# Second attention: eight of a unit's 64 products for maxima copied out of PSUM by ScalarE and folded by GpSimd

### What is the reference?

```python
def _L1_attn_ref(x, q_w1, q_b1, q_w2, q_b2, k_w1, ..., proj_w, proj_b):
    DIM = 128
    HEADS = 16
    HIDDEN = 512

    def _mlp(x, w1, b1, w2, b2):
        h = jax.nn.gelu(x @ w1 + b1, approximate=False)
        return h @ w2 + b2
    Bx, Nx, C = x.shape
    hd = C // HEADS
    scale = hd ** (-0.5)
    q = split_heads(_mlp(x, q_w1, q_b1, q_w2, q_b2))
    k = split_heads(_mlp(x, k_w1, k_b1, k_w2, k_b2))
    v = split_heads(_mlp(x, v_w1, v_b1, v_w2, v_b2))
    attn = jnp.einsum('bhqd,bhkd->bhqk', q, k) * scale
    attn = jax.nn.softmax(attn, axis=-1)
    out = jnp.einsum('bhqk,bhkd->bhqd', attn, v)
    out = out.transpose(0, 2, 1, 3).reshape(Bx, Nx, C)
    return out @ proj_w + proj_b
```

### What was edited?

Items 0, 2, 12, 14, 32, 34, 44 and 46 of each unit are no longer reduced by VectorE from PSUM. ScalarE copies each of them (128x512, float32) into half of one of four SBUF buffers CB. For each pair of copies (items i and i + 2, which are the two key halves of the same queries and head) GpSimd takes the elementwise maximum by a subtraction, a clamp at zero and an addition, first of the two copies (512 wide) and then of the two halves of that result (256 wide). VectorE reduces the remaining 128x256 at item i + 16. The bank of a copied item is free once ScalarE has copied it; the allocation of banks counts this in. Columns i + 2 of the maxima are set once to a very low constant, so that the joining of the maxima stays as it was.

```diff
+COPIED = (0, 12, 32, 44)
+SHORT = {begin + 16: begin for begin in COPIED}
...
+        CB = [moe_w[:, i * 2 * BLK:(i + 1) * 2 * BLK] for i in range(len(COPIED))]
...
+        def copied_at(i):
+
+            return i // 32 * 2 + (i % 32 > 10) if i in COPIED or i - 2 in COPIED else None
...
             def take(key):
-                which = min((w for w in MAXBANKS if frees[w] is not None), key=lambda w: frees[w])
-                fill[key], bank_of[key], free[key], frees[which] = len(fill), which, frees[which], None
+                which = min(MAXBANKS, key=lambda w: frees[w])
+                bank_of[key], free[key] = which, frees[which][1:]
+                fill[key] = len(fill)
 
             def give(key):
                 read[key] = len(read)
-                frees[bank_of[key]] = read[key] + 1
+                if key in bank_of:
+                    frees[bank_of[key]] = (len(fill), "d_maxread", read[key] + 1)
 
             def item(u, i):
                 take((u, i))
-                give((u, i))
+                if copied_at(i) is None:
+                    give((u, i))
+                else:
+                    copy[u, i] = len(copy)
+                    frees[bank_of[u, i]] = (len(fill), "d_copied", copy[u, i] + 1)
+                if i in SHORT:
+                    give(("short", u, SHORT[i]))
...
+            for begin in COPIED:
+                last = pool.memset(m_2[:, begin + 2:begin + 3], GONE)
...
-            for pair in range(2):
-                maximum_parts(0, pair)
+            def fold(u, begin):
+
+                j = u * len(COPIED) + COPIED.index(begin)
+                cb = CB[j % len(COPIED)]
+                pool.wait_ge(M["d_copied"], COPY[u, begin + 2] + 1)
+                for level in range(2):
+                    w = BLK >> level
+                    a, z = cb[:, 0:w], cb[:, BLK:BLK + w] if level == 0 else cb[:, w:2 * w]
+                    done = j * 6 + level * 3
+                    pool.tensor_tensor(a, a, z, ALU.subtract).then_inc(M["d_folded"], 1)
+                    pool.wait_ge(M["d_folded"], done + 1)
+                    pool.tensor_scalar(a, a, 0.0, None, ALU.max).then_inc(M["d_folded"], 1)
+                    pool.wait_ge(M["d_folded"], done + 2)
+                    pool.tensor_tensor(a, a, z, ALU.add).then_inc(M["d_folded"], 1)
+                    if level == 0:
+                        pool.wait_ge(M["d_folded"], done + 3)
+
+            fold(0, COPIED[0])
+            fold(0, COPIED[1])
+            maximum_parts(0, 0)
+            fold(0, COPIED[2])
+            fold(0, COPIED[3])
+            maximum_parts(0, 1)
+            fold(1, COPIED[0])
+            fold(1, COPIED[1])
             for u in range(1, UNITS):
                 if u >= 2:
                     stage_values(u // NG, u % NG)
-                for pair in range(2):
-                    maximum_parts(u, pair)
+                maximum_parts(u, 0)
+                fold(u, COPIED[2])
+                fold(u, COPIED[3])
+                maximum_parts(u, 1)
+                if u + 1 < UNITS:
+                    fold(u + 1, COPIED[0])
+                    fold(u + 1, COPIED[1])
...
+            def copy_item(u, i):
+                if copied_at(i) is None:
+                    return
+                act.wait_ge(M["d_maxfill"], FILL[u, i] + 1)
+                if u and i in COPIED:
+                    act.wait_ge(M["d_maxread"], READ["short", u - 1, i] + 1)
+                half = (i not in COPIED) * BLK
+                act.activation(CB[copied_at(i)][:, half:half + BLK], bank(BANK[u, i]), ACT.Copy).then_inc(M["d_copied"], 1)
+
             def exp_unit(u):
                 nxt = u < UNITS - 1
                 for s in range(STEPS):
+                    if item_at(u, s, 0):
+                        copy_item(*item_at(u, s, 0))
...
+            for i in range(UNIT_MAX):
+                copy_item(0, i)
             for pair in range(2):
                 max_row(0, 0, pair)
+            for i in range(AHEAD):
+                copy_item(1, i)
             for u in range(UNITS):
...
-                if FREE[u, i]:
-                    pe.wait_ge(M["d_maxread"], FREE[u, i])
+                read_by, count = FREE[u, i]
+                if count:
+                    pe.wait_ge(M[read_by], count)
...
             def reduce_item(u, i):
-                dve.wait_ge(M["d_maxfill"], FILL[u, i] + 1)
-                dve.tensor_reduce(m_2[:, i:i + 1], bank(BANK[u, i]), AX_X, ALU.max).then_inc(M["d_maxread"], 1)
+                if copied_at(i) is None:
+                    dve.wait_ge(M["d_maxfill"], FILL[u, i] + 1)
+                    dve.tensor_reduce(m_2[:, i:i + 1], bank(BANK[u, i]), AX_X, ALU.max).then_inc(M["d_maxread"], 1)
+                if i in SHORT:
+                    begin = SHORT[i]
+                    dve.wait_ge(M["d_folded"], 6 * (u * len(COPIED) + COPIED.index(begin) + 1))
+                    dve.tensor_reduce(m_2[:, begin:begin + 1], CB[copied_at(begin)][:, 0:BLK // 2], AX_X, ALU.max)\
+                       .then_inc(M["d_maxread"], 1)
```

More of the change, by code:

```diff
@@ L260, in adaln_two_layers @@
             ld_x ld_cond ld_l0 ld_moe ld_l1 ld_ffn
-            filled_sb ident_made band_made sel_made tri_made
+            filled_sb ident_made band_made sel_made
             rows_made ks_made
@@ L269, in adaln_two_layers @@
             c_vturned c_v9 d_vunit
-            d_maxfill d_maxread d_nmax d_nstep d_nm3 d_fill d_read d_pv d_osb d_orec
+            d_maxfill d_maxread d_copied d_folded d_nmax d_nstep d_nm3 d_fill d_read d_pv d_osb d_orec
             mod_rows_mm mod_rows filled
@@ L311, in item_at @@
             return (v, i) if v < UNITS else None
+        def copied_at(i):
+            return i // 32 * 2 + (i % 32 > 10) if i in COPIED or i - 2 in COPIED else None
         def count_banks():
-            fill, read, bank_of, free = {}, {}, {}, {}
-            frees = {which: 0 for which in MAXBANKS}
+            fill, read, bank_of, free, copy = {}, {}, {}, {}, {}
+            frees = {which: (0, "d_maxread", 0) for which in MAXBANKS}
             def take(key):
-                which = min((w for w in MAXBANKS if frees[w] is not None), key=lambda w: frees[w])
-                fill[key], bank_of[key], free[key], frees[which] = len(fill), which, frees[which], None
+                which = min(MAXBANKS, key=lambda w: frees[w])
+                bank_of[key], free[key] = which, frees[which][1:]
+                fill[key] = len(fill)
             def give(key):
                 read[key] = len(read)
-                frees[bank_of[key]] = read[key] + 1
+                if key in bank_of:
+                    frees[bank_of[key]] = (len(fill), "d_maxread", read[key] + 1)
             def item(u, i):
                 take((u, i))
-                give((u, i))
+                if copied_at(i) is None:
[5 more added lines that the diff above has]
+                    give(("short", u, SHORT[i]))
             def sums(u, qh):
@@ L347, in count_banks @@
             sums(UNITS - 1, 1)
-            return fill, read, bank_of, free
-        FILL, READ, BANK, FREE = count_banks()
+            return fill, read, bank_of, free, copy
+        FILL, READ, BANK, FREE, COPY = count_banks()
         block = ctx.enter_context(nc.Block())
@@ L484, in _ @@
             pool.affine_select(out=before[:, :], in_=before[:, :], compare_op=ALU.is_ge, fill=0.0, base=-1,
-                               pattern=[[1, P]], channel_multiplier=-1).then_inc(M["tri_made"], 1)
+                               pattern=[[1, P]], channel_multiplier=-1).then_inc(M["sel_made"], 1)
             def inverse_root(key, it, n):
@@ L1185, in sums_turn @@
                 pe.wait_ge(M["d_osb"], u * 2 + qh + 1)
-                pe.wait_ge(M["d_maxread"], FREE["sums", u, qh])
+                read_by, count = FREE["sums", u, qh]
+                pe.wait_ge(M[read_by], count)
                 turn(BANK["sums", u, qh], o_sb, KT, "d_maxfill")
@@ L1273, in ranks @@
                 last.then_inc(M["g_rank"], 1)
-            pe.wait_ge(M["tri_made"], 1)
+            pe.wait_ge(M["sel_made"], 4)
             turn_rows(0)
```

### What does the profiler show before the change?

How to read it: one execution, slowest core, us unless ns; L and a number is a source line. 1 busy time by engine, 2 the same in 40 slices (tenths; PEclk the granted TensorE clock), 3 DMA queues, 4 the chain that set the end, 5 groups by cost and what they waited for, 6 DMA issues and landing times.

```text
span 1677.5 us, 22693 instructions
## 1 busy us (share of the span) xinstructions
PE 1440.7 (86%) x7356; PEld 616.1 (37%) x7356; DVE 1067.9 (64%) x2627; ACT 955.0 (57%) x1264; POOL 323.3 (19%) x455
## 2 busy tenths in 40 slices
PE   4776499999979997999999999999999986409992
PEld 2555255555546662122222222222222224306661
DVE  3432566655533325899999999999999706513334
ACT  1342377666644441188777777787778883204551
POOL 4001100000044431000000000000000003753552
PEclk9996599999989997599999999999999997559996
DMA  9920000000003325000000000000000010123425
GB/s 290 191 61 1 0 1 1 1 1 1 1 12 82 88 82 114 0 20 20 20 19 17 13 21 17 17 17 19 20 20 1 2 51 12 50 84 85 109 55 168
DMA packets 67565, 74.78 MB, mean 45 GB/s; under 512 B 8272, under 2 KB 54385, under 8 KB 67071
## 3 DMA queue, kind: packets, MB, share of 16 engines
q1 hardware_dynamic: 63103, 65.39, 14.5%
q0 software_dynamic: 4352, 8.02, 1.6%
HBM read 37.38 MB, written 36.75 MB: 44 GB/s over the span
## 4 chain that ended last, share of the span: by engine, by line
PE 54%; DVE 28%; issue 8%; POOL 4%; ACT 3%; DMA 2%; SPq 0%; DVEq 0%; POOLq 0%; ACTq 0%
DVE m L1703 22%; PE banks L1180 7%; PE banks L1137 6%; PE banks L1023 6%; PE banks L1091 5%; PE banks L1315 4%; PE banks L1323 3%; PE banks L890 3%; PE banks L891 3%; PE banks L892 3%; POOL slot_rows L619 3%; PE banks L884 3%; PE banks L1166 2%; PE banks L908 2%; PE banks L1046 1%
## 5 line engine op out<-in xcount | busy, mean ns | idle before, releaser
L1703 DVE TENSOR_REDUCE m<-banks 128x1 f32<-128x512 f32 x1024 | 633.7, 682 | 34.9 <-PE banks L1137 34.9
L802 ACT ACTIVATE shared<-banks 128x1024 f32<-128x1024 f32 x512 | 498.3, 1022 | 134.9 <-PE banks L1166 134.9
L1137 PE MATMUL banks<-shared 48*128 48x512 bf16 x1024 | 355.4, 403 | 26.9 <-DMA shared<-k_parts 10.0
L1166 PE MATMUL banks<-shared 51*128 51x512 bf16 x1024 | 277.7, 384 | 4.4 <-ACT shared L802 3.5
L1180 PE MATMUL banks<-shared,v_unit 128*9 128x512 f32 x2048 | 268.6, 596 | 0.9 <-ACT shared L802 0.5
L1137 PEld LDWEIGHTS banks<-shared 48*128 48x128 bf16 x1024 | 78.7, 94 | 430.5 <-DVE m L1703 383.1
L1581 DVE TENSOR_TENSOR shared<-shared,banks 128x512 f32<-128x512 f32 x128 | 87.9, 687 | 94.4 <-ACT shared L731 76.0
L1023 PE MATMUL banks<-shared,moe_w 128*128 128x512 f32 x288 | 146.7, 592 | 0.0
L722 ACT ACTIVATE shared<-banks 128x512 f32<-128x512 f32 x144 | 85.8, 596 | 89.2 <-PE banks L892 89.2
L872 ACT ACTIVATE shared<-banks,ffn_b 128x360 f32<-128x360 f32 x96 | 53.8, 560 | 108.4 <-PE banks L1315 107.4
L890 PE MATMUL banks<-part,up_lo 128*128 128x512 f32 x144 | 106.1, 737 | 0.0
(11 more groups left out here) (253 smaller groups left out, 1899.5 us busy)
## 6 DMA issues: line engine op xcount, KB each, us to landing
slot_rows<-far_row SPq DMA_DIRECT2D x1, 8910.0 KB, 64.9
shared<-slot_rows SPq DMA_DIRECT2D x16, 556.9 KB, 6.5
q_parts<-shared SPq DMA_DIRECT2D x48, 128.0 KB, 2.3
k_parts<-shared SPq DMA_DIRECT2D x48, 128.0 KB, 2.3
shared<-q_parts SPq DMA_DIRECT2D x64, 96.0 KB, 2.6
shared<-k_parts SPq DMA_DIRECT2D x64, 96.0 KB, 2.7
token_rows<-zero_row SPq DMA_DIRECT2D x1, 4096.0 KB, 75.7
shared<-token_rows SPq DMA_DIRECT2D x16, 256.0 KB, 5.7
```

The lines of the kernel that those rows point to most:

```text
L802: act.activation(PB[:, p0:p0 + 2 * BLK], bank(pair_of_banks, 2), ACT.Exp, scale=SCALE1).then_inc(M["d_read"], 1)
L1137: pe.matmul(bank(BANK[u, i]), QS[rows, q0:q0 + P], KS[rows, k0:k0 + BLK], start=True, stop=True)\
L1166: last = pe.matmul(bank(first + hh), KS[rows, k0:k0 + P], QM[rows, q0:q0 + BLK], start=True, stop=True)
L1703: dve.tensor_reduce(m_2[:, i:i + 1], bank(BANK[u, i]), AX_X, ALU.max).then_inc(M["d_maxread"], 1)
```

### How long did it take before?

| | before |
|---|---|
| median of 3 runs | 1682.13 us (1679.71 to 1682.44) |
| the profiled execution | 1679.3 us |
| its span | 1677.5 us |
| PE busy | 1440.7 us (86%) |
| VectorE (DVE) busy | 1067.9 us (64%) |
| ScalarE (ACT) busy | 955.0 us (57%) |
| GpSimd (POOL) busy | 323.3 us (19%) |
| mean granted TensorE clock | 0.913 |

### What did the forecast say?

VectorE was taken as fullest engine, 515.41 of 540 us in the second attention. Relief of 79 less 22 us, 57, counted at 60%, gave 34 us: likeliest 1648 us, range 1627 to 1678.

### What happened to the run time?

About level: a run takes 0.16% more time than it did.

| | before | after |
|---|---|---|
| median | 1681.39 us (20 runs) | 1684.41 us (20 runs) |
| ratio after / before, 95% interval | | 1.0016 (1.0010 to 1.0022) |
| span of the profiled execution | 1677.5 us | 1681.6 us |

The account below looks back on a forecast made before the run.

Parts of the forecast that it names:

- VectorE is relieved by 57 us: On VectorE in the second attention: 128 of 1024 reductions go, 79 us; 64 half-wide ones from SBUF return, 22 us.
- ScalarE has room for the copies: ScalarE in the second attention: 128 copies, 76 us, fit some 145 us free; 57 us less span leaves about 12 idle.
- Two steps with two copies last 3.14 us on ScalarE instead of 2.47: ScalarE, as narrow a limit as VectorE after the relief, takes 3.14 us for two steps with two copies, not 2.47.
- The banks already filled let VectorE work on, and the next steps run faster than 2.47 us until the banks are full again; 60% of 57 us is 34 us: Three banks for maxima carry VectorE through most of a copy stretch, next steps catch up; 34 of 57 us counted.
- GpSimd needs 5 us a fold and comes in time: GpSimd's folds take 20 of 42 us a unit; the result is wanted over 8 us after the second copy.
- The strongest way to a slower kernel, 1735 us: Three-bank buffering does nothing; each copy pair costs 0.67 us on ScalarE, half reductions on top; slower overall given 0.13.

### Why was the prediction wrong?

**The main cause.** A half unit is 16 steps with 32 products for maxima, and a double step is two steps with four of them, measured on TensorE from one block of products with the values to the next. Numbered from 0 in each half unit, products 0, 2, 12 and 14 are the copied ones. The change took 1.8 us of reductions a half unit from VectorE, but packed into two double steps, and a double step cannot fall below TensorE's own 1.95 us. So relief of that size alone, with shorter reductions of the same products and nothing added (the bare relief), makes the half unit 0.98 us shorter (21.27 to 20.29 us; kernel 1650.9 against 1683.7 us in the same comparison). What the change needs to get that relief costs more than this. First, the two reductions of folded results stand where VectorE sets the pace: with the copies cut to 8 columns and no wait for the bank, the half unit takes 20.87 us, 0.58 more than with the bare relief, and cutting these reductions from 256 to 8 columns brought it down to 20.36 us (kernel 1669.2 to 1652.8 us). Second, ScalarE's copies of 512 columns cost 0.51 us: 21.38 us with them against 20.87 us with copies of 8 columns (short copies), the same whether TensorE's wait until ScalarE has emptied the bank is kept or not (kernel 1684.4 against 1670.1 and 1669.2 us). Thus -0.98 + 0.58 + 0.51 = +0.11 us a half unit.

This split holds for costs taken away in this order. The two costs partly hide each other: products 0 to 3 take 2.37 us with full copies and 2.34 us with short ones, because the reduction of a folded result has slowed them already. What shorter reductions would gain with the copies at full length was not tried.

The copies reach TensorE in two ways. The first is the wait for the bank. It is seen in the timeline after, in the double step of products 12 to 15, which takes 2.37 us where it takes 1.95 us with short copies:

```profile
1216.50 0.39 PE L1198 MATMUL banks<-shared 48*128 48x512 bf16 x1
...
1216.93 0.60 ACT L845 ACTIVATE moe_w<-banks 128x512 f32<-128x512 f32 x1
...
1217.57 0.09 PEld L1198 LDWEIGHTS banks<-shared 48*128 48x128 bf16 x1 [0.53 <-ACT moe_w L845]
```

The product starts at 1216.50 and ends 0.39 later, the copy follows at once and ends at 1217.53. TensorE comes to the product that goes into the same bank three places later, loads its weights only at 1217.57 after an idle time of 0.53 us, and everything behind it in its program, the values included, is late with it.

The second is ScalarE's own row of work. In the next double step, products 16 to 19, TensorE waits for an exponential that stands behind both copies (the same place of another half unit after):

```profile
896.17 0.60 ACT L845 ACTIVATE moe_w<-banks 128x512 f32<-128x512 f32 x1
...
896.67 1.02 ACT L858 ACTIVATE shared<-banks 128x1024 f32<-128x1024 f32 x1
...
897.57 0.60 ACT L845 ACTIVATE moe_w<-banks 128x512 f32<-128x512 f32 x1
898.05 2.88 ACT L858 ACTIVATE shared<-banks 128x1024 f32<-128x1024 f32 x3
...
899.14 0.10 PEld L1227 LDWEIGHTS banks<-shared 51*128 51x128 bf16 x2 [0.70 <-ACT shared L858]
```

That double step takes 2.54 us. The two together, products 12 to 19, take 4.91 us, against 4.94 us before and 4.42 us with short copies or with the bare relief: there the copies give back nearly all that the relief won. With full copies and no wait for the bank they take 1.95 and 2.82, together 4.77 us, and TensorE waits 0.97 us for the exponential. In that time VectorE gets through a reduction of a folded result, so that products 20 to 23 fall from 2.71 to 2.47 us, and the half unit is at 20.97 us, only 0.10 us over that with short copies. With full copies added to the kernel before, nothing changes at all (half unit 21.27 us): at 2.47 us a double step, ScalarE has the time. Its four exponentials and two copies need about 4.7 us of those 4.94 (an estimate from 0.92 and 0.52 us from one start to the next).

VectorE waits for the late products in turn: in 700 to 1240 us its idle time before reductions grew from 17.7 to 58.8 us.

Point by point:

- *VectorE is relieved by 57 us.* Right. Reductions follow each other every 0.62 us at 512 columns and 0.33 at 256, so 128 x 0.62 - 64 x 0.33 = 58 us. The Trainium skill, "VectorE: DVE Perf Modes", section on the perf-mode tier table, has a reduction at its slowest rate from SBUF as well as from PSUM. The trace agrees: 256 columns took 407 ns from SBUF, and 415 ns from PSUM in the kernel with the bare relief.
- *ScalarE has room for the copies.* Right in sum and at the old pace: the same eight copies a unit added to the kernel before cost nothing (ratio 0.9996). At the pace that the relief allows, 4.42 us for products 12 to 19, it has not.
- *Two steps with two copies last 3.14 us on ScalarE instead of 2.47.* The mechanism was there, and its size was too large: two exponentials and two copies lasted 2.84 us on ScalarE from start to start, and a double step of 2.82 us showed it where nobody waited for the bank. The sum had put whole durations behind each other, but each instruction starts before the one ahead of it ends (a copy lasts 600 ns, and the next instruction starts 0.49 us after its start). In the changed kernel the wait for the bank spread the delay over two double steps, 2.37 and 2.54 us.
- *The banks already filled let VectorE work on, and the next steps run faster than 2.47 us until the banks are full again; 60% of 57 us is 34 us.* This is the step that failed. No double step after a relieved one was faster than 2.47 us: 2.54 us with the change, 2.47 us with the relief alone. The four double steps with copies (products 0 to 7 and 12 to 19) took 9.82 us, against 9.88 us before and 8.91 us with the bare relief. That the bare relief was indeed worth 33 us, close to the 34, is luck: it came for another reason (2.47 less 1.95 us, twice a half unit), and the sum took its 34 us as the net of the whole change. It set the reductions of folded results off against the relief at that same rate, where VectorE pays them nearly in full (0.58 of 2 x 0.33 us), and had no term for the wait on the bank.
- *GpSimd needs 5 us a fold and comes in time.* Mis-sized but harmless. A fold takes 1.27 + 1.49 + 1.27 us at 512 columns and 0.73 + 0.84 + 0.73 at 256, together 6.3 us. The reductions of folded results waited for it for 0.0 us in the steady stretch, and without the folds the kernel took 1684.5 us, no less than the change.
- *The strongest way to a slower kernel, 1735 us.* It had the right sign and named both costs that came, the copies on ScalarE and the added reductions, but set no relief against them; the loss was 3 us in all. Its own terms, 64 pairs of copies at 0.67 us and 64 reductions at 0.35 us on top of 1682 us, add up to about 1747 us and not to 1735.

### What carries over to other kernels?

Read relief in the stretch where it lands: it counts only down to the next engine's own time there (here 2.47 to 1.95 us for four products), and what lies beyond is lost. Two relieved products in every double step waste half of it; whether one in each would pay in full was not tried. Work that comes back to the relieved engine counts in full wherever that engine sets the pace. And when another engine takes over emptying a buffer, price the path producer, copy, release, producer, and that engine's row of work in the stretch where the copies stand, at the pace hoped for and not at the old one: copies that cost nothing at 2.47 us a double step cost half a microsecond a half unit once the relief would have let TensorE go at 1.95.

### What was not expected of the hardware?

- On GpSimd a clamp in float32 (one tensor and a constant, in place) is slower than a subtraction of two tensors: 1.49 against 1.27 us at 128x512, 0.84 against 0.73 us at 128x256. The conversion to bfloat16, 0.61 us at 128x512 in the trace of before, from which the clamp had been priced, was no guide.
- Copies on ScalarE overlap what follows: a copy lasts 600 ns by itself, but the exponential behind it starts 0.49 us after the copy's start (1216.93 to 1217.42 us). The same copy from SBUF lasts 631 ns, and the exponential starts 0.52 us after.
- VectorE's reductions did not feel GpSimd's 358 us of work in 540: 683 ns each with the folds, 682 ns before. The Trainium skill, "SBUF — State Buffer", section "SBUF: two separate sides", says that GpSimd locks out only VectorE operations in a two-port mode or with two SBUF inputs. The trace agrees for these reductions, which have one input, in PSUM.
